# Two layers on one core: nine stages between attention and scan become two, and the first pair's maxima move between V's tiles

**Profiler page.** How to read it: one execution, slowest core, us unless ns; L and a number is a source line. 1 busy time by engine, 2 the same in 40 slices (tenths; PEclk the granted TensorE clock), 3 DMA queues, 4 the chain that set the end, 5 groups by cost and what they waited for, 6 DMA issues and landing times. The chain is left out here.

```text
span 3783.7 us, 58323 instructions
## 1 busy us (share of the span) xinstructions
PE 3476.2 (92%) x21032; PEld 2443.4 (65%) x21032; DVE 2669.8 (71%) x5060; ACT 1896.8 (50%) x2408; POOL 910.9 (24%) x823
## 2 busy tenths in 40 slices
PE   8669999999999678973899999999999999979998
PEld 6424444444444367862677777777777777758886
DVE  3077777777777362444799989998899888973444
ACT  3116666666667621121466666666666666644332
POOL 0102222222222100000344443444344434430000
PEclk9869999999999887975999999999999999989999
DMA  7414434343342120032555565556555655550000
GB/s 227 68 24 112 85 100 103 85 113 90 102 87 98 49 93 1 1 142 91 192 175 180 184 210 180 175 175 220 180 175 176 217 176 171 170 172 29 34 12 23
DMA packets 244478, 463.10 MB, mean 122 GB/s; under 512 B 43041, under 2 KB 56609, under 8 KB 240353
## 3 DMA queue, kind: packets, MB, share of 16 engines
q1 hardware_dynamic: 241840, 446.80, 38.7%
q10 hardware_dynamic: 2352, 12.58, 0.8%
HBM read 363.57 MB, written 95.16 MB: 121 GB/s over the span
## 5 line engine op out<-in xcount | busy, mean ns | idle before, releaser
L461 ACT ACTIVATE probs<-prob_scores 128x1024 f32<-128x1024 f32 (+3 forms) x640 | 572.3, 896 | 440.4 <-PE prob_scores L389 432.4
L409 PE MATMUL times_v<-probs,VS 128*64 128x256 f32 (+2 forms) x4608 | 614.0, 383 | 13.9 <-ACT outT L488 12.8
L508 DVE TENSOR_REDUCE part_max<-ring 128x1 f32<-128x512 f32 x768 | 494.1, 686 | 124.9 <-PE ring L381 123.2
L59 PE MATMUL sc_pip<-sc_xh,sc_wl 128*128 128x512 f32 x1024 | 453.7, 443 | 27.2 <-DMA sc_xl<-x_low 21.2
L409 PEld LDWEIGHTS times_v<-probs,VS 128*64 128x64 f32 x4608 | 280.2, 136 | 254.5 <-issue 163.7
L61 PE MATMUL sc_pip<-sc_xh,sc_wh 128*128 128x512 f32 x1024 | 405.8, 396 | 0.0
L1388 POOL TENSOR_TENSOR sc_xdd<-sc_xdt,sc_small 128x512 f32<-128x512 f32 x128 | 248.3, 1940 | 641.9 <-DVE sc_xdt L1610 641.9
L60 PE MATMUL sc_pip<-sc_xl,sc_wh 128*128 128x512 f32 x1024 | 402.5, 393 | 0.0
L381 PE MATMUL ring<-KS,QS 48*128 48x512 f32 (+3 forms) x1280 | 265.4, 410 | 75.3 <-DVE part_max L508 27.4
L1601 DVE SCALAR_TENSOR_TENSOR sc_ca<-sc_xr,sc_chan,sc_ca 128x512 f32<-128x512 f32 x384 | 293.2, 763 | 13.6
L389 PE MATMUL prob_scores<-QS,KS 50*128 50x512 f32 (+3 forms) x1280 | 299.6, 465 | 1.9 <-ACT probs L461 1.9
(11 more groups left out here) (331 smaller groups left out, 7268.8 us busy)
## 6 DMA issues: line engine op xcount, KB each, us to landing
sc_wh<-scan_W_high SPq DMA_DIRECT2D x256, 256.0 KB, 2.7
sc_wl<-scan_W_low SPq DMA_DIRECT2D x256, 256.0 KB, 3.0
sc_ce<-scan_expa SPq DMA_DIRECT2D x128, 512.0 KB, 5.2
sc_woh<-scan_Wo_high SPq DMA_DIRECT2D x128, 256.0 KB, 3.9
sc_wol<-scan_Wo_low SPq DMA_DIRECT2D x128, 256.0 KB, 4.7
w_raw<-in_Wg SPq DMA_DIRECT2D x64, 256.0 KB
scan_W_high<-w_hi SPq DMA_DIRECT2D x64, 256.0 KB, 2.0
scan_W_low<-w_lo SPq DMA_DIRECT2D x64, 256.0 KB, 2.3
```

The lines of the kernel that those rows point to most:

```text
L59: pe.matmul(out, ll, rh, start=start, stop=False)
L409: mm = pe.matmul(po[MV * s:MV * (s + 1), CHUNK - w + n * h:CHUNK - w + (n + 1) * h], VS[p % 2][:, j, :], PT[u % NPT][:, s, n * h:(n + 1) * ...
L461: act.activation(PT[u % NPT][:, :, 0:w], pb[u % 2][:, :, 0:w], ACT.Exp).then_inc(exped, 1)
L508: dve.tensor_reduce(to, slot(n)[:, 0:w], AX.X, ALU.max).then_inc(emptied, 1)
```

**Starting point.**

| | before |
|---|---|
| time, median of 3 (lowest to highest) | 3778.76 us (3778.57 to 3779.24) |
| the profiled execution: its time, its span | 3785.41 us, 3783.7 us |
| PE, DVE, ACT, POOL busy | 92%, 71%, 50%, 24% of the span |
| granted TensorE clock, mean | 0.95 of full speed |

**Computes.**

```python
# differential attention, 16 pairs of heads, causal
aw   = softmax(q @ k.T * scaling + causal)             # 32 half heads of 16
aw   = aw[:, :, 0] - lam * aw[:, :, 1]                 # one map per pair
attn = rms_norm(aw @ v) * (1 - LAMBDA_INIT)            # per pair, 32 columns
x1   = layernorm(x + attn @ Wo)
# 8 experts of width 64, the best two of a softmax, with low-rank parts
w    = top2(softmax(x1 @ G))
moe  = sum_e w[e] * (silu(x1 @ gate[e]) * (x1 @ up[e])) @ down[e] + low-rank part
x2   = layernorm(x1 + moe)
# state-space scan: inputs
B, C = silu(conv4(x2 @ W_B)), silu(conv4(x2 @ W_C))    # 128 columns each
dt   = softplus(x2 @ W_dt + dt_bias)                   # 64 heads
# then cumulative sums of dt * A by 128 tokens, exp of them, C B^T, and the scan itself
```

**Patch.**

- `qkv`: the buffers of the first two pairs' Q and K rows are now shared with attention; before that they hold the parts of Wq and Wk. After Q and K are stored, the rows of both pairs are loaded while V is multiplied, and from V's third tile on the score tiles of pair 0 are multiplied between V's tiles, VectorE taking their maxima. V keeps two accumulator banks, the maxima have six. K's last chunk is made before Q's last.
- `attention`: starts with pair 0's maxima given; ScalarE waits for the norm table after the lambda exponential, not ahead of it.
- `attend_out` replaces `rms_norm`, `turn`, `project_out`, the second `turn` and the routing half of `moe`: one block, 21 slots, each of which handles several tiles of 128 tokens in different steps.
- `experts` replaces the expert half of `moe`, the third `turn` and the four blocks of `scan_inputs`: one block, 26 slots; scan inputs are made by chunks of 512 tokens, four parts each, from slot 8 on. The step product has the weights stationary (64 x 512 outputs) and is transposed after. x2 and its parts are stored tile by tile.
- Weights are split into parts inside the two blocks, on ScalarE, VectorE and GpSimd; unused constants go away.

The diff, cut to its core (the steps of a slot stand in the order of each engine, without the conditions that drop a step whose tile doesn't exist):

```diff
 def qkv(...):
+    tiles = max_tiles()
+    RING, NV, SKIP = 6, 2, 2
+    first_tile = [max(n - SKIP, 0) * len(tiles) // (TT - SKIP) for n in range(TT + 1)]
...
             def _(sp):
...
+                sp.wait_ge(ready, 5)
+                sp.wait_ge(prod, len(outs))
+                for b in range(2):
+                    load_pair(sp, g.QS[b], g.KS[b], QD, KD, b, loaded[b])
...
             def _(dve):
...
+                for t, (i, c, w) in enumerate(tiles):
+                    for s in range(2):
+                        n = 2 * t + s
+                        bank, to = ps[NV + n % RING], g.part[:, i, s, c:c + 1]
+                        dve.wait_ge(filled, n + 1)
+                        if c == i // 4:
...
+                            dve.tensor_tensor_reduce(out=g.masked[:, s, 0:w], in0=bank[:, 0:w], in1=g.later[:, CHUNK - w:], scale=1.0,
+                                                     scalar=NEG, op0=ALU.add, op1=ALU.max, accum_out=to).then_inc(emptied, 1)
+                        else:
+                            dve.tensor_reduce(to, bank[:, 0:w], AX.X, ALU.max).then_inc(emptied, 1)
             def _(pe):
...
                 for i in range(TT):
...
                     mm.then_inc(v_prod, 1)
+                    if i == SKIP:
+                        pe.wait_ge(loaded[0], 16 * 12)
+                        pe.wait_ge(low, len(outs))
+                    for t in range(first_tile[i], first_tile[i + 1]):
...
+                        for s in range(2):
+                            rows = slice(64 * s, 64 * s + 3 * HD)
+                            pe.matmul(ps[NV + (2 * t + s) % RING][:, 0:w], g.QS[0][rows, q * P:(q + 1) * P],
+                                      g.KS[0][rows, c * CHUNK:c * CHUNK + w], start=True, stop=True).then_inc(filled, 1)
 def attention(...):
...
-                pe.wait_ge(setup, 11)
-                for t in range(NM):
-                    max_scores(0, t)
+                pe.wait_ge(setup, 6)
                 turn_maxima(0)
...
-                act.wait_ge(norm_in, 16)
                 act.wait_ge(lam_sum, 2)
                 act.activation(le[:, 2:4], le[:, 0:2], ACT.Exp).then_inc(lam_exp, 1)
+                act.wait_ge(norm_in, 16)
...
+def attend_out(nc, g, x_dram, A, X, xh, xl, lr, w, Wo, first, gate, up, mv):
+    SLOTS = TT + 5
+        pa, po, px = ([pb(f"ao_{n}{b}", [P, EK, P]) for b in range(2)] for n in ("pa", "po", "px"))
+        pf = [pb(f"ao_pf{b}", [P, AR]) for b in range(2)]
...
+            def _(pe):
+                for s in range(SLOTS):
+                    turn_a(s)
+                    turn_x(s - 3)
+                    route(s - 4)
+                    project(s - 1)
+            def _(act):
+                for s in range(SLOTS):
+                    high_a(s)
+                    high_x(s - 3)
+                    keep_l(s - 4)
+                    rms(s + 2)                  # Sqrt
+                    square(s + 3)
+                    root(s - 1)                 # Sqrt
...
+                    if r == 0 and 0 <= b < NB:  # each fourth slot from 7 on
+                        act.activation(ex[:, 4 * b:4 * b + 4, :], ex[:, 4 * b:4 * b + 4, :], ACT.Exp).then_inc(exped, 1)
+            def _(dve):
+                for s in range(SLOTS):
+                    scale(s + 1)
+                    low_a(s)
+                    low_x(s - 3)
+                    sums(s + 2)
+                    norm(s - 2)
+                    keep_s(s - 4)
+                    add(s - 1)                  # add, bn_stats, bn_aggr, + eps
...
+                    shift(b), choose(b)         # softmax and best two, four tiles at a time
+def experts(nc, g, X, xh, xl, lr, w, space, sources, chan_bc, dt_bias, A_log, mv, hist, x2, D):
+    LAG = 8
+    SLOTS = TT + LAG + 2
+        pg, pu, pd = pb("ex_pg", [P, E]), pb("ex_pu", [P, E]), pb("ex_pd", [P, E])
+        pt, pl, px = pb("ex_pt", [P, FK, P]), pb("ex_pl", [P, P]), pb("ex_px", [P, EK, P])
+        misc = [pb(f"ex_misc{b}", [P, CHUNK]) for b in range(2)]
...
+            def _(pe):
+                for s in range(SLOTS):
+                    gate_up(s)
+                    times_down(s - 2)
+                    turn_gated(s - 1)
+                    turn_x(s - 4)
+                    scan_part(c, part)          # c, part = divmod(s - LAG, 4)
+            def _(act):
+                for s in range(SLOTS):
+                    act.activation(sg, pg[:, :], ACT.Silu).then_inc(silu, 1)
+                    high_gated(s - 1)
+                    high_x(s - 4)
+                    root(s - 2)                 # Sqrt
+                    scan_part(c, part)
+            def _(dve):
+                for s in range(SLOTS):
+                    gate(s)
+                    norm(s - 3)
+                    add(s - 2)
+                    low_gated(s - 1)
+                    low_x(s - 4)
+                    scan_part(c, part)          # 1: step sizes; 2: convolution, parts; 3: C B^T masked
```

More of the change, by code:

```diff
@@ L82, in qkv @@
         v_prod, v_done = g.sem("v_prod"), g.sem("v_done")
-        outs = [(w, m, c) for c in range(NCH) for w in range(2) for m in range(EK)]
+        ready, loaded = g.sem("first_ready"), [g.sem(f"first_loaded{b}") for b in range(2)]
+        filled, emptied = g.sem("first_filled"), g.sem("first_emptied")
+        outs = [(w, m, c) for c in range(NCH - 1) for w in range(2) for m in range(EK)]
+        outs += [(w, m, NCH - 1) for w in (1, 0) for m in range(EK)]
+        K_DONE = len(outs) - EK
         with nc.Block() as block:
@@ L105, in _ @@
                     sp.wait_ge(out[i], 32 * (len(outs) // NS))
+                sp.wait_ge(ready, 5)
+                sp.wait_ge(prod, len(outs))
+                for b in range(2):
+                    load_pair(sp, g.QS[b], g.KS[b], QD, KD, b, loaded[b])
+                for b in range(2):
+                    sp.wait_ge(loaded[b], 16 * 12)
             @block.scalar
@@ L204, in step_tiles @@
         return [(q, t)] if q < PAIRS else []
-    place = {("max", 0, t, s): 2 * t + s for t in range(NM) for s in range(2)}
-    place["turn", 0] = 2 * NM
+    place = {("turn", 0): 0}
     for t in range(EARLY):
@@ L273, in attention @@
         out_inv, out_weight, out_weighed, out_done = (g.sem("out_" + n) for n in ("inv", "weight", "weighed", "done"))
+        loads = lambda q: 16 * 12 * (q // NQK + (q % NQK > 1))
         def load(sp, b, pair):
[L276 to L280, removed]
+            load_pair(sp, QS[b], KS[b], QD, KD, pair, loaded[b])
         def max_rows(sp, b):
@@ L338, in keep_weights @@
                             load_weights(k + 2)
-                sp.wait_ge(setup, NQK)
-                for q in range(2):
-                    load(sp, q, q)
+                sp.wait_ge(setup, NQK - 1)
                 sp.dma_start(w_norm[:, :, :], norm_table).then_inc(norm_in, 16)
@@ L375, in max_scores @@
                     w = tile_width(t)
-                    if t == 0:
-                        pe.wait_ge(loaded[q % NQK], (q // NQK + 1) * 16 * 12)
+                    if t == 0 and q > 1:
+                        pe.wait_ge(loaded[q % NQK], loads(q))
                     await_ring(place["max", q, t, 1])
@@ L555, in _ @@
                 dve.wait_ge(lam, 4)
-                dve.wait_ge(setup, 11)
-                for t in range(NM):
-                    maxima(0, t)
+                dve.wait_ge(setup, 6)
                 split_maxima(0)
@@ L575, in _ @@
                 combine(PAIRS - 1, NCH - 1)
[L578 to L604, removed]
@@ L607, in rms_norm @@
-def rms_norm(nc, g, A):
+EX = 8
+EF = 64
+RANK = 16
+FK = EX * EF // P
+LR = EX * RANK
+AR = LR + EX
+def attend_out(nc, g, x_dram, A, X, xh, xl, lr, w, Wo, first, gate, up, mv):
+    SLOTS = TT + 5
+    NB = TT // 4
     with ExitStack() as ctx:
         sb = lambda name, shape, dt=F32: ctx.enter_context(nc.sbuf_tensor(name, shape, dt))
[L611 to L639, removed]
-                    dve.tensor_tensor(a, a, ms[:, i, :].unsqueeze(2).to_broadcast([P, PAIRS, VD]), ALU.mult).then_inc(scaled, 1)
@@ L656, in _, with load_x @@
             def _(sp):
-                if weights is not None:
-                    weights.load_all(sp)
+                def load_x(i):
+                    sp.dma_start(xin[i % 2][:, :], x_dram[i * P:(i + 1) * P, :]).then_inc(x_in[i % 2], 16)
+                sp.dma_start(raw_o, by_row(Wo)).then_inc(w_in[0], 16)
+                sp.dma_start(raw_f, by_row(first)).then_inc(w_in[1], 16)
+                for i in range(2):
+                    load_x(i)
+                sp.dma_start(raw_g, by_row(gate)).then_inc(w_in[2], 16)
@@ new lines, in _, with turn_a, project, turn_x @@
+            @block.tensor
+            def _(pe):
+                def turn_a(i):
+                    pe.wait_ge(scaled, i + 1)
+                    if i >= 2:
+                        pe.wait_ge(a_low, i - 1)
+                    for k in range(EK):
```

(133 more changed lines are left out.)

1071 lines of the change are left out of this document (539 added, 532 removed).

**Predicted.** The prediction saw time lost at the start and in nine stages in a row, mostly one engine working in each. 3779 less 48 for the start and 72 for those stages gave about 3660 us, range 3600 to 3725.

**Outcome.** Faster: a run takes 4.1% less time than it did.

The changed kernel took 3623.88 us (median of 4, 3622.37 to 3626.26) where the kernel before took 3779.0: a ratio of 0.9586, 95% interval 0.957 to 0.9603, or 155 us less. The profiled executions span 3620.7 and 3783.7 us, 163.0 apart; the one of the kernel before ran longer than its median. TensorE is busy 95% of the span (92% before), VectorE 74% (71%), and TensorE's mean granted clock is 0.976 (0.950).

The account below looks back on a forecast made before the run.

Parts of the forecast that it names:

- both places: Start of the kernel, and 1300 to 1800 us between attention and scan: claimed to give back 48 and 72 us.
- The start: V and the first pairs' row maxima: attention was to begin its units 45 to 50 us earlier, wholly on the path.
- The step: Before attention: some 45 us of V hide behind the rows' load and the maxima taken between V's tiles.
- the old row maxima: Before attention's units: 80 maxima at VectorE's own pace, remaining about 50 us of VectorE work after the change.
- The first new stage: `attend_out`, after attention: sixteen tiles with filling, draining and Wo's loading make 145 to 165 us where about 175 were spent.
- The pace: `attend_out`, per tile: VectorE 6.5 to 7 us in all, TensorE about 6.3 at full clock, about 10.5 at half.
- the danger that the prediction named: `attend_out`: TensorE stays at half clock, 215 us; with expert tiles at 15 us, near 3800 us; slower had chance 0.05.
- Filling, draining and Wo's loading: `attend_out`: time on top of its sixteen tiles, counted within the 145 to 165 us without a size of its own.
- The second new stage: `experts`, before the scan: TensorE sets the pace, some 10 us per tile; 270 us in all where 325 were.
- The ScalarE table loads between Silu and square root: `experts`: activation table changes, with one-bank buffers, could stretch an expert tile to 15 us, the stage to 355 us.
- two chunks beside them: `experts`: two chunks of scan inputs hide partly beside the expert tiles, costing 25 to 30 us on TensorE.
- the last two: `experts`: two scan-input chunks after the last tile, serial vector chains with little overlap, about 30 us each.

**Why the prediction was right.**

The forecast was 3660 us, in 3600 to 3725, and the time is 3623.9: the direction and both places were right. Both gains were forecast too small, some 48 us at the start where 55.2 were measured and some 72 between attention and scan where 107.8 were, and one mechanism was wrong in its weights.

- **The start, forecast at 45 to 50 us, measured 55.2** (58.4 at attention's end). That the number came so near is luck: what the forecast named is worth 28.4 us of it. The step was: V's 45 us hide behind the rows' load and the maxima. Hiding the load was right and is worth some 18 us, what is left between two runs. But taking the maxima between V's tiles, which names the change, is worth only 10.3 us by the trace: with the maxima moved behind V's last tile the kernel took 3633.1 us, still 150 us less than the kernel before beside it (3782.9). Between the tiles the maxima start before their rows are there, and TensorE waits 12.4 us for them. The other 26.8 us stood in no term. The forecast took the old row maxima to run at VectorE's own pace, some 50 us of work. They are 43 to 45 us of work, and in the kernel before they took 57, as VectorE waited for scores in three banks: with the maxima behind V, three banks in place of six cost 14.2 us (VectorE busy 24.62 of 31 us in place of 31.00). And ScalarE's wait for the norm table, which stood in the diff as a moved line, cost 12.6 us: moved alone in the kernel before it took 3782.9 to 3769.8.
- **The first new stage, forecast at 145 to 165 us where about 175 were, measured 135.3 where 167.4 were.** The pace was right: 16 tiles pass from 1250.6 to 1352.2 us, 6.4 us each, with VectorE the busiest engine (third column of this window of the changed kernel, 88.17 of 103 us), as the sum of its passes at 0.69 us each had said. TensorE did not stay at half clock, the danger that the prediction named: it was granted 0.91 there.

```profile
1251.00:1354.00 103.00, 84.94 (x460) 70.80 (x459) 88.17 (x214) 40.97 (x95) 9.63 (x2) 0.91 0.15 45
```

  Filling, draining and Wo's loading together were the mis-sized term: the forecast leaves some 41 to 53 us for them beside the tiles, and about 32 us remain beside those 103. That overlap of tiles is what pays is shown: with the same instructions in tile order the stage took 180 us more, at clock 0.59, and the kernel 3805.0 us.
- **The second new stage, forecast at 270 us where 325 were, measured 254.9 where 330.6 were.** TensorE sets its pace as forecast: 25 of 25 us busy in 1400 to 1425, some 9.9 us a tile. The ScalarE table loads between Silu and square root, which I feared, are there in the trace (1283 ns each) and hold nothing up there: ScalarE was busy only 11 of those 25 us, and TensorE had no gap. The terms came out so: the tiles alone take 167 us with their draining (165 forecast), two chunks beside them add some 25 us (25 to 30 forecast), and the last two, put at 30 us each, take some 25 each, after which TensorE waits some 10.6 us for the scan's first loads. So the chunks at the end and the draining, which the sum counted on top of the tiles, were put too high. What the sum did not say is where the gain comes from: only 23 us of the 75.7 are chunks beside experts (with all four put behind them, the kernel took 3645.5 us), and some 22 us were to be had from the step product's shape alone (in the kernel before: 3783.2 to 3762.2 us).

The main cause, then: steps of different tiles that run side by side in place of stages in a row. Read from the traces' 163 us, the first new stage gives 32.1 us, and loses 180 without the overlap; chunks of scan inputs beside expert tiles give 23.2; loading rows and taking maxima during V 28.4. That is some 84 us. Another 49 come from local repairs that needed no new schedule: the step product's shape (22.0), the score banks (14.2), the norm table's wait (12.6). Each was measured on a kernel of its own, two of them in the kernel before, so the sums are estimates, good to some 3 us a term (the unchanged second stage took 330.6 and 327.7 us in two traces). The 30 us that are left lie in the second new stage. By the landmarks some 19 go with the third transposition, which now stands in the expert slots (155 and 31 us before, 167 with the scan inputs put behind the tiles), and some 11 with scan inputs by chunks, beyond the product's shape (144 us before, 111 then, 22 of the difference being the shape). Neither was tried alone, so their cause stays open.

**What to carry to other kernels.**

When a large change is forecast as one overlap, list the small things that came with it, a moved wait, a deeper ring, an operand that changed sides, and price each by its own rows; here they were three tenths of the gain. Staggering paid here, where the busiest engine's share of a tile (some 6 us) is short beside the tile's whole way through the engines (some 20 us, 315 us for 16 tiles in tile order); merging the stages into one block without staggering cost more than the stages did (319.5 us from the last scores to the first gate product, 171.6 before). When a stage starts late, look whether a wait for an unrelated load stands ahead of the work that it needs.

**What the runs showed of the hardware.**

A busy TensorE can be granted the lower clock. In the kernel before, the routing stage kept TensorE busy nearly without a gap (weight loads 41.03 of 42 us), and the granted clock stayed at its lower level (0.50, 1.2 GHz):

```profile
1412.00:1454.00 42.00, 41.20 (x192) 41.03 (x192) 2.65 (x16) 4.44 (x17) 0.44 (x2) 0.50 0.00 1
```

A routing product took 415 ns there (median); in the changed kernel, where routing stands among the other steps of the first new stage and the granted clock was 0.91, the same product took 275 ns:

```profile
L61 PE MATMUL moe_ar<-first_high,xT_high x64: 414/415/416, 1412.9 to 1453.2; 128*128 128x136 f32 x64
```

```profile
L51 PE MATMUL ao_pf<-ao_wf_high,rows_high x64: 272/275/416, 1271.6 to 1366.5; 128*128 128x136 f32 x64
```

The Trainium skill, page "TensorE: Matmul & The Clock Gate", Part 1, says that activity releases the throttle; in this window the trace does not agree, as TensorE worked through it and the clock stayed down. What the runs show is this one stage; none of them separates what kept its clock down.

The second is the price of ring depth: with the clock at 0.52, TensorE and VectorE take turns over three banks (VectorE busy 24.62 of 31 us), and with six banks VectorE has no gap (31.00 of 31 us) at 0.53. The Trainium skill, page "Perfetto Trace Analysis", section "Matmul Optimizations", advises to use all 8 banks; the trace agrees, with 14.2 us for 80 tiles of scores between three and six banks for them, beside V's two.
